# Four graph layers in one kernel: layer 2 mixes before its weights, in a new order, with no loop

### Which function is being tuned?

```python
# layer 0: attention
weight = adj * jnp.exp(query @ keyt.T)           # query, keyt, value: linear in h
x = x + (weight / weight.sum(2, keepdims=True)) @ value
# layer 1: diffusion, three hops
Xw = X @ Wv + bv;  sj = Xw @ aw[:d, 0];  si = Xw @ aw[d:, 0]
alpha = A * jnp.exp(leaky_relu(sj[:, None, :] + si[:, :, None] + ab[0], 0.2))
transition = alpha / (alpha.sum(-1, keepdims=True) + 1e-12)
H = X @ Wk[0] + bk[0] + (T @ X) @ Wk[1] + bk[1] + (T @ T @ X) @ Wk[2] + bk[2]   # T: transition
x = x + relu(H)
# layer 2: graph attention
Wh = h @ W;  e = leaky_relu(Wh @ a[:256] + (Wh @ a[256:]).T, 0.2)
attention = softmax(where(adj > 0.5, e, NEG_INF), axis=1)
x = x + elu(attention @ Wh)
# layer 3
q, k = split(h @ W_qk.T);  w = softmax(((q @ k.T) / 8 * adj).sum(-1, keepdims=True), axis=1)
x = x + w * (h @ W_v.T)
```

### What was edited?

Layer 2 no longer normalizes, transposes and splits h before W. As attention @ (h @ W) = (attention @ h) @ W, it mixes first. GpSimd writes `hc` = relu(x2 - mean); the factor `rstd2` goes into `att2` and into the two attention columns, which VectorE now forms as dot products with the rows W a. The product `mixh` comes out already transposed, is split, and then multiplied by W. The scalings by row sums in layers 1 and 2 move from VectorE to GpSimd, `kbias` moves to ScalarE, and the means are subtracted without a negated copy. Hops 1 and 0 share one product of 512 columns. The blocks of every engine stand in a new order, with 9 stages and another PSUM layout, and `run` writes out all 40 steps.

```diff
-STAGES = 7
+STAGES = 9
 def run(eng, step):
-    full_from = (STAGES + 3) // 2
-    for k in range(2 * full_from):
-        step(0, k, lambda g: 0 <= k - g < PAIRS)
-    with eng.Fori(full_from, PAIRS // 2) as t:
-        for c in range(2):
-            step(t, c, lambda g: True)
-    for k in range(PAIRS, PAIRS + STAGES):
+    for k in range(PAIRS + STAGES - 1):
         step(0, k, lambda g: 0 <= k - g < PAIRS)
# GpSimd
-  last = pool.tensor_scalar(normed2[:, s, 0], x2[:, s, 0], negmean2[:, s, 0:1], rstd2[:, s, 0:1],
-                            ALU.add, ALU.mult)
...
+  for j in range(G):
+      last = pool.tensor_scalar(hc[:, s, j], x2[:, s, j], moments2[:, s, j, 0:1], 0.0, ALU.subtract, ALU.max)
+  for j in range(G):
+      last = pool.tensor_scalar(att2[:, s, j], exp2[:, s, j], suminv2[:, s, j:j + 1], rstd2[:, s, j:j + 1], ALU.mult, ALU.mult)
+  for j in range(G):
+      last = pool.tensor_scalar(trans[:, s, j], alpha[:, s, j], rowinv1[:, s, j:j + 1], None, ALU.mult)
# VectorE
-  last = vec.tensor_tensor(att2[:, s], exp2[:, s], suminv2[:, s].unsqueeze(2).broadcast_to([P, G, N]), ALU.mult)
-  last = vec.tensor_tensor(trans[:, s], alpha[:, s], rowinv1[:, s].unsqueeze(2).broadcast_to([P, G, N]), ALU.mult)
-  last = vec.scalar_tensor_tensor(h_lo2[:, s], turn2, 0.0, h_hi2[:, s].bitcast(F32), ALU.max, ALU.subtract)
+  last = vec.tensor_tensor(mixh_lo[:, s], mixh, mixh_hi[:, s].bitcast(F32), ALU.subtract)
+  for j in range(G):
+      for v in range(2):
+          last = vec.tensor_tensor_reduce(dot_terms[:, s, j, v], hc[:, s, j], attention_rows[:, v], rstd2[:, s, j:j + 1], 0.0,
+                                          ALU.mult, ALU.add, accum_out=cols2[:, s, j, v:v + 1])
# TensorE
-  last = pe.transpose(turn2[:, c, N * 0:N * 1], normed2[:, s, 0, P * c:P * (c + 1)], ident[:, :])
-  last = accumulate(pe, wh[:, j, 0:D + 2], [(h_hi2[:, s, :, N * j:N * (j + 1)], w) for w in w_wh], start=True)
-  last = accumulate(pe, wh[:, j, 0:D + 2], [(h_lo2[:, s, :, N * j:N * (j + 1)], w_wh[0])], stop=True)
-  last = pe.matmul(mix2[:, j, :], att2[:, s, j], wh_sb[:, s, j, 0:D], start=True, stop=True)
+  last = pe.matmul(mixh[:, c, N * j:N * (j + 1)], hc[:, s, j, P * c:P * (c + 1)], att2[:, s, j], start=True, stop=True)
+  last = accumulate(pe, v2[:, j, :], [(mixh_hi[:, s, :, N * j:N * (j + 1)], w) for w in w_wh], start=(j == 0))
+  last = accumulate(pe, v2[:, j, :], [(mixh_lo[:, s, :, N * j:N * (j + 1)], w_wh[0])], stop=(j == G - 1))
-  last = accumulate(pe, hop1[:, j, :], [(h_hi1[:, s, :, N * j:N * (j + 1)], w) for w in w_hop1], start=(j == 0))
-  last = accumulate(pe, hop0[:, j, :], [(h_hi1[:, s, :, N * j:N * (j + 1)], w) for w in w_hop0], start=(j == 0))
+  last = accumulate(pe, hop10[:, j, :], [(h_hi1[:, s, :, N * j:N * (j + 1)], w) for w in w_hop10], start=True)
...
```

More of the change, by code:

```diff
@@ L211, in graph_layers_kernel @@
         s_load_adjT0 = [sem(f"load_adjT0_{i}") for i in range(2)]
+        s_load_adj1 = [sem(f"load_adj1_{i}") for i in range(2)]
+        s_load_adjT2 = [sem(f"load_adjT2_{i}") for i in range(2)]
         s_stat0 = sem("stat0")
@@ L232, in graph_layers_kernel @@
         s_rowinv0 = sem("rowinv0")
+        s_xb = sem("xb")
         s_x1 = sem("x1")
-        s_load_adj1 = [sem(f"load_adj1_{i}") for i in range(2)]
         s_stat1 = sem("stat1")
@@ new lines, in step @@
+                if live(5):
+                    p, s = pair(t, at - 5)
+                    act.wait_ge(s_hop1_t, p + 1)
+                    last = act.activation(hop1_upper[:, s], hop10[:, :, 0:D], ACT.Copy)
+                    last.then_inc(s_hop1_up, 1)
+                if live(2):
+                    p, s = pair(t, at - 2)
+                    if first(p):
+                        act.wait_ge(s_vectors, 1)
+                    act.wait_ge(s_keyq_lo, p + 1)
+                    for m in range(C):
+                        last = act.activation(keyq_sb[:, s, m, :], keyq[:, m, :], ACT.Identity, bias=vectors[:, m:m + 1])
+                    last.then_inc(s_keyq_out, 1)
@@ new lines, in step @@
+                if live(4):
+                    p, s = pair(t, at - 4)
+                    act.wait_ge(s_sjrow, p + 1)
+                    for j in range(G):
+                        last = act.activation(z1[:, s, j], sjrow[:, N * j:N * (j + 1)], ACT.Identity, bias=hop2_cols[:, s, j, 0:1])
+                    last.then_inc(s_z1, 1)
+                if live(2):
+                    p, s = pair(t, at - 2)
+                    act.wait_ge(s_val0_lo, p + 1)
+                    last = act.activation(kbias[:, s], val0[:, :, 0], ACT.Identity, bias=vectors[:, 2:3])
+                    last.then_inc(s_kbias, 1)
@@ L557, in step @@
+                if live(2):
+                    p, s = pair(t, at - 2)
+                    last = act.activation(val0_sb[:, s, :, 0:D], val0[:, :, 1:1 + D], ACT.Copy)
+                    last.then_inc(s_val0_out, 1)
+                if live(8):
+                    p, s = pair(t, at - 8)
                     act.wait_ge(s_w3col, p + 1)
@@ L640, in step @@
-                if live(0):
-                    p, s = pair(t, at - 0)
-                    if first(p):
-                        split_upper1()
-                    act.wait_ge(s_keyq_lo, p + 1)
-                    for m in range(C):
-                        last = act.activation(keyq_sb[:, s, m, :], keyq[:, m, :], ACT.Identity, bias=vectors[:, m:m + 1])
-                    last.then_inc(s_keyq_out, 1)
             run(act, step)
@@ L681, in transition_product @@
+            def transition_product(pe, out, s, j, upper, rest, closed=False):
                 for a, b in ((transT_upper, upper), (transT_upper, rest), (transT_rest, upper)):
                     last = pe.matmul(out, a[:, s, N * j:N * (j + 1)], b[:, s, j], start=False,
-                                     stop=(j == G - 1 and a is transT_rest))
+                                     stop=(a is transT_rest), skip_group_check=closed)
                 return last
             def step(t, at, live):
+                if live(5):
+                    p, s = pair(t, at - 5)
+                    if first(p):
+                        pe.wait_ge(s_lower1, 4)
+                    pe.wait_ge(s_val0_out, upto(p + 3))
+                    for j in range(G):
+                        last = accumulate(pe, hop10[:, j, :], [(h_hi1[:, s, :, N * j:N * (j + 1)], w) for w in w_hop10], start=True)
+                if live(2):
+                    p, s = pair(t, at - 2)
+                    if first(p):
+                        pe.wait_ge(s_lower0, 1)
+                    if exists(p - 5):
+                        pe.wait_ge(s_elu_pos, p - 4)
+                    pe.wait_ge(s_hi0, p + 1)
+                    for m in range(C):
+                        last = accumulate(pe, keyq[:, m, :], [(w[:, :, P * m:P * (m + 1)], h_hi0[:, s]) for w in w_kq], start=(m == 0))
@@ L688, in step @@
                 if live(6):
                     p, s = pair(t, at - 6)
+                    pe.wait_ge(s_dots2, p + 1)
+                    for j in range(G):
+                        last = pe.transpose(wh1row[:, N * j:N * (j + 1)], cols2[:, s, j, 0:1].broadcast_to([N, P]), ident[:, :])
+                    last.then_inc(s_wh1row, 1)
+                if live(5):
+                    p, s = pair(t, at - 5)
+                    pe.wait_ge(s_trans, p + 1)
+                    pe.wait_ge(s_exp0, upto(p + 3))
+                    for j in range(G):
+                        last = pe.transpose(transT[:, N * j:N * (j + 1)], trans[:, s, j], ident[:, :])
+                    last.then_inc(s_transT, 1)
@@ new lines, in step @@
+                if live(5):
+                    p, s = pair(t, at - 5)
+                    for j in range(G):
+                        accumulate(pe, hop10[:, j, :], [(h_lo1[:, s, :, N * j:N * (j + 1)], w_hop10[0])])
+                        last = pe.matmul(hop10[:, j, D:2 * D], ones_r[:, :], hop_bias[:, :], start=False, stop=False)
+                if live(5):
+                    p, s = pair(t, at - 5)
+                    pe.wait_ge(s_transT_rest, p + 1)
+                    for j in range(G):
+                        last = transition_product(pe, hop10[:, j, 0:D], s, j, hop2_upper, hop2_rest)
+                    last.then_inc(s_hop1_t, 1)
@@ new lines, in step @@
+                if live(2):
+                    p, s = pair(t, at - 2)
+                    pe.wait_ge(s_lo0, p + 1)
+                    for m in range(C):
+                        last = accumulate(pe, keyq[:, m, :], [(w_kq[0][:, :, P * m:P * (m + 1)], h_lo0[:, s])], stop=(m == C - 1))
+                    last.then_inc(s_keyq_lo, 1)
+                if live(4):
+                    p, s = pair(t, at - 4)
+                    pe.wait_ge(s_norm1_0, p + 1)
+                    if exists(p - 2):
+                        pe.wait_ge(s_z2, p - 1)
+                    for c in range(C):
+                        last = pe.transpose(turn1[:, c, N * 0:N * 1], normed1[:, s, 0, P * c:P * (c + 1)], ident[:, :])
```

(208 more changed lines are left out.)

933 lines of the change are left out of this document (317 added, 616 removed).

### What does the profiler show before the change?

How to read it: one execution, slowest core, us unless ns; L and a number is a source line. 1 busy time by engine, 2 the same in 40 slices (tenths; PEclk the granted TensorE clock), 3 DMA queues, 4 the chain that set the end, 5 groups by cost and what they waited for, 6 DMA issues and landing times.

```text
span 636.2 us, 14189 instructions
## 1 busy us (share of the span) xinstructions
PE 608.4 (96%) x4584; PEld 584.9 (92%) x4584; DVE 535.7 (84%) x2065; ACT 334.9 (53%) x869; POOL 305.4 (48%) x424
## 2 busy tenths in 40 slices
PE   6799999999999999999999999999999999999863
PEld 6689999999999999999999999999999999999853
DVE  1678988989888889988888999888889898889862
ACT  1455655555556555555565555555555555555421
POOL 1354544455655445466454455654544556533311
PEclk9999999999999999999999999999999999999976
DMA  7112012111111111111111111101111111001100
GB/s 232 34 35 69 16 43 59 59 52 42 48 38 58 58 58 58 50 41 38 45 58 58 58 58 41 50 25 58 58 58 58 58 33 51 32 34 35 37 31 33
DMA packets 24727, 32.61 MB, mean 51 GB/s; under 512 B 2806, under 2 KB 15484, under 8 KB 24700
## 3 DMA queue, kind: packets, MB, share of 16 engines
q1 hardware_dynamic: 24700, 32.27, 15.9%
HBM read 23.87 MB, written 8.39 MB: 51 GB/s over the span
## 4 chain that ended last, share of the span: by engine, by line
PE 92%; DVE 3%; ACT 2%; POOL 1%; DMA 1%; issue 1%; POOLq 0%; DVEq 0%
PE psum L84 54%; PE psum L682 7%; PE psum L859 5%; PE psum L764 4%; PE psum L819 4%; PE psum L891 2%; PE psum L772 1%; PE psum L786 1%; PE psum L780 1%; PE psum L749 1%; PE psum L698 1%; PE psum L835 1%; PE psum L899 1%; PE psum L743 1%; PE psum L905 1%; PE psum L868 1%
## 5 line engine op out<-in xcount | busy, mean ns | idle before, releaser
L84 PE MATMUL psum<-w_hi,h_hi 128*128 128x258 f32 (+2 forms) x768 | 219.7, 313 | 1.9 <-ACT h_hi L552 1.8
L84 PE MATMUL psum<-w_lo,h_hi 128*128 128x258 f32 (+2 forms) x768 | 205.3, 294 | 0.0
L84 PEld LDWEIGHTS psum<-w_hi,h_hi 128*128 128x128 f32 x768 | 146.3, 191 | 3.5 <-issue 2.2
L84 PEld LDWEIGHTS psum<-w_lo,h_hi 128*128 128x128 f32 x768 | 146.7, 191 | 0.8
L84 PE MATMUL psum<-w_hi,h_lo 128*128 128x258 f32 (+2 forms) x768 | 136.0, 300 | 0.0
L84 PEld LDWEIGHTS psum<-w_hi,h_lo 128*128 128x128 f32 x768 | 109.4, 191 | 0.0
L435 POOL TENSOR_TENSOR rstd<-vareps,minus_half 128x2 f32<-128x2 f32 x32 | 22.1, 690 | 163.8 <-DVE vareps L1117 163.8
L456 POOL TENSOR_TENSOR rstd<-vareps,minus_half 128x2 f32<-128x2 f32 x32 | 30.5, 954 | 53.7 <-DVE vareps L1174 53.6
L414 POOL TENSOR_TENSOR rstd<-vareps,minus_half 128x2 f32<-128x2 f32 x32 | 22.6, 706 | 61.0 <-DVE vareps L996 61.0
L587 ACT ACTIVATE z<-psum,si 128x128 f32<-128x128 f32 x64 | 20.0, 363 | 55.7 <-PE psum L835 54.3
L1199 DVE TENSOR_TENSOR hop_rest<-psum,hop_upper 128x512 fp32r<-128x512 f32 x32 | 22.1, 691 | 29.1 <-ACT hop_upper L526 29.1
(11 more groups left out here) (153 smaller groups left out, 1752.0 us busy)
## 6 DMA issues: line engine op xcount, KB each, us to landing
x<-x_in SPq DMA_DIRECT2D x32, 256.0 KB, 2.7
adjT<-adjT_in SPq DMA_DIRECT2D x64, 128.0 KB, 2.1
y_out<-y SPq DMA_DIRECT2D x32, 256.0 KB, 2.0
adj<-adj_in SPq DMA_DIRECT2D x32, 128.0 KB, 2.1
w_all<-weights_in SPq DMA_DIRECT2D x1, 770.0 KB, 7.4
w_all<-weights_in SPq DMA_DIRECT2D x1, 642.0 KB, 7.2
w_setup<-setup_in SPq DMA_DIRECT2D x1, 517.0 KB, 5.7
w_setup<-setup_in SPq DMA_DIRECT2D x1, 514.0 KB, 4.3
```

The costliest lines, as they stand in the source:

```text
L84: last = pe.matmul(out, a, b, start=(start and n == 0), stop=(stop and n == len(steps) - 1))
```

### How fast was the old version?

| | |
|---|---|
| median of three runs | 635.15 us |
| span of the profiled execution | 636.2 us |
| each run's own time (none is given for the profiled execution beside its span) | 639.41, 634.89, 635.15 us |
| TensorE products, weight loads | 608.4 us (96%), 584.9 us (92%) |
| VectorE, ScalarE, GpSimd | 535.7 us (84%), 334.9 us (53%), 305.4 us (48%) |
| chain that ended last | TensorE 92%, VectorE 3%, ScalarE 2% |

### Did it help?

The kernel now needs 16.1% more time.

The changed kernel takes 739.06 us (736.0 to 742.32), the kernel before 637.21 us beside it: a ratio of 1.1606, 95% interval 1.1549 to 1.1663. It is 16% slower, and the prediction said 621 us.

What follows compares the result with a forecast made beforehand. The prediction took TensorE to bound the kernel: 18.2 us per pair falling to 17.6, about 18 us back over 32 pairs, less 4 us for fill and drain, gave 621 us, range 607 to 637.

Steps and rivals of the forecast that it cites:

- the sum: TensorE's pair falls from 18.2 to 17.6 us; 32 pairs give about 18 us back, against 4 us for fill and drain.
- time saved on VectorE: VectorE loses four means, two scalings of 0.39 us and a few small operations per pair.
- The way to the other side: Dots over 0.6 us each, or VectorE-GpSimd waits reaching TensorE: VectorE sets 18.5 us per pair, 648 us; slower by over 1%: 0.14.
- TensorE's saving: TensorE's work per pair falls from about 18.2 to 17.6 us, through transposes, wider products and fewer waits.
- The transposes' 0.35 us: The four transposes of layer 2 leave TensorE, 0.35 us per pair.
- Twelve products of 512 columns: Hops 1 and 0 on TensorE, in place of 24 products of 256 columns: some 0.1 us of overhead saved per pair.
- the mix as eight products of 128 columns: Layer 2's early mix on TensorE takes the same time as four products of 256 columns, 0.87 us.
- fewer waits: Fewer waits on TensorE save another 0.1 us per pair.
- Fill and drain: One more pipeline step, whose fill and drain lie in dependency chains, costs 4 us.
- A dot product: VectorE gets four dot products of 256 columns per pair, estimated at 0.4 us each.
- 16.4 us per pair, 93%: VectorE's busy time stays at about 16.4 us, 93% of the shorter pair.
- writing out the steps costs nothing: Writing the program out without the loop should cost nothing, as the mostly written-out stretch holds as many TensorE products.

### Why was the prediction wrong?

**The main cause.** The change drops the negated mean, and so turns GpSimd's six normalizations per pair from add-then-multiply into subtract-then-multiply. On 128 x 256 the first form takes 0.555 us and the second 1.224 us. With that one word changed back, and nothing else, the changed kernel took 637.42 us in place of 739.06, 102 us less; with the negated means written again by VectorE and added, 637.43 us. With subtract put into the kernel before, with nothing else changed, the operations took 1.22 us and more there too, and the kernel 658.54 us in place of 634.83, 24 us more. So the slowness belongs to the operation, and its price to the order it stands in.

**The failed step: GpSimd had no term in the sum.** The prediction wrote down that the means would no longer be negated, and booked it as time saved on VectorE. It did not ask what the operation that reads the mean would then cost on GpSimd, although the page before gave a price for the old form only. Nor did it add anything for the scalings that move to GpSimd. GpSimd was busy 48% before, and so there seemed to be room. The room was there in sum, but not in the ring of waits described next: the six operations grew from 0.555 us (undisturbed) to 1.224 us each, 4.0 us per pair, and a pair from 18.27 to 21.55 us.

**Why it cost 102 us and not 24.** In the new order GpSimd's normalizations stand between `trans` and `att2`. TensorE's mix waits for `att2`; VectorE's `rowinv` comes after work that waits for TensorE; and `trans` waits for `rowinv`. Around this ring GpSimd takes 12.4 us and the way back 8.6 us, 20.9 us in all; with the rounds in which TensorE's granted clock fell to the lower level (0.58 over one such stretch of 3.4 us), a pair took 21.55 us in the mean. Six times 0.67 us, 4.0 us, leave some 17.6 us, below the 17.9 us that TensorE needs in the new order, and with add in place of subtract a pair did take 18.05 us, with TensorE busy over 99%. In the kernel before GpSimd waited 8.0 us per pair for VectorE (13.4, 17.4 and 56.7 us in 11 pairs). With subtract put in there, those waits fell to 3.2 us, so that 4.7 of the 5.3 us that the eight slower operations add went into waiting time, and a pair grew only from 18.27 to 18.70 us; the rest of the 24 us lies in fill and drain. That the order makes the difference between 24 and 102 us is read from the chain of waits; no run moved the normalizations alone.

**The way to the other side was named, and priced wrong.** The prediction spoke of waits between VectorE and GpSimd handed on to TensorE, with 18.5 us per pair and 648 us. The mechanism is close to what happened, but it was not VectorE that set the pair: VectorE was busy 78 to 79%, and GpSimd held 12.4 of the ring's 20.9 us. The price was a guess at VectorE's load; the ring was not added up.

**Even without the slow form 621 us was too low.** With the normalizations and the scaling `trans` in their short forms (and add in `hc`, which did not shorten it) the kernel took 634.47 us. Two terms were off. TensorE's saving was put at 0.6 us per pair; a pair went from 18.27 to 17.89 us, so it was 0.4. The transposes' 0.35 us make nearly all of it. Twelve products of 512 columns came out at a pitch of 0.23 us against 24 of 256 at 0.12, 0.1 us in all at most; the mix as eight products of 128 columns took 0.89 to 0.94 us where four of 256 had taken 0.87; and nothing is left for fewer waits. Fill and drain were put at 4 us more than before. From the first pair's row sum of layer 0 to the fourth pair's of layer 1 it took 65.4 us (23.84 to 89.27 us) in place of 58.2 (27.16 to 85.37 us; with the loop written out, 58.2 again). The end came 46.2 us after the last pair's row sum, in place of 43.4. That makes some 10 us, against 11 us that the steady part saved, so almost nothing was left.

**VectorE looked like the limit and was not.** A dot product came out as estimated, at 0.41 us from start to start with the reading of its sum. The prediction put VectorE at 16.4 us per pair, 93%; the run with the short forms showed 97%, 17.4 us. The difference is one VectorE operation, in 25 of 32 pairs, that stood while a GpSimd addition of 128 x 512 ran beside it, 1.1 us per pair in the steady part; without that 16.3 us are left. That did not set the pair, as leaving out two of the four dot products moved it from 17.89 to 17.87 us only. It did shorten the fill, by 3.4 us, and the kernel without the two took 627.37 us.

**What was right.** That writing out the steps costs nothing: the kernel before without its loop took 636.7 us against 634.83, a ratio of 1.0025 with an interval from 0.9995 to 1.0055. That TensorE's work per pair falls, and that four dot products at 0.4 us each would not make VectorE the limit.

**What stays open.** Which of the forms GpSimd runs quickly, and why, was not searched; the changed kernel was not tried with `hc` off GpSimd, or with the normalizations in another place of its order. Why VectorE's operations stand while GpSimd's addition runs was not tested either.

### What carries over to other kernels?

Give each operation that a change alters a price of its own, on the engine where it runs, even if only one word of it changes; where the profile has no row for the new form, it is unknown and widens the range. An engine at half load is not free when its work is one arc of a ring: add up the ring, operation by operation, and compare it with the fullest engine. When after a change no engine is full any more, look for that ring in the chain of waits first. A high busy share can be waiting too: compare an operation's time from one instance to the next before you call its engine the limit.

### What did the runs show of the hardware that was not expected?

GpSimd's operation with a scalar per partition has quick and slow forms. On 128 x 256 elements in fp32: add then multiply 0.555 us, subtract then multiply 1.224 us, subtract then max 1.14 us and add then max 1.14 us (undisturbed instances). The two with max take the constant 0 as their second operand where the others take a scalar per partition, so they do not tell the operation from the operand. On 128 x 128: two multiplications 0.45 us, one multiplication alone 0.60 us (the second of each pair), so the shorter formula was the slower one. The Trainium skill says in "GPSIMD Engine Reference", section "Engine selection", of elementwise add, multiply and max that with one input they run roughly at line rate on this engine. These runs do not agree: add then max took 2.1 times as long as add then multiply on one shape, so no single rate fits both. Subtract, which that row does not name, costs a factor of 2.2.

An operation of VectorE can stand while GpSimd works beside it. With the short forms on GpSimd, VectorE's `alpha` took 1.38 us in place of 0.28, or the first dot product 1.51 us in place of 0.48, in 25 of 32 pairs, and went on 0.08 to 0.22 us after the end of GpSimd's `xb`.
